# Idle TensorE matmuls in three pauses, and the last outputs and copies in another order, in a binarized convolution with involution on eight cores

## The diff under test

Idle matmuls read a zeroed weight tile and write a PSUM bank that is overwritten later. Ten more run at the start, ten after the spreading of the maxima, fourteen ahead of the first unit and five between the last two rounds of transposes. Group 1 is arranged two units earlier in the program and its outputs come four units earlier. Of the last arranging copies, that of rows 16 to 27 goes from ScalarE to GpSimd, behind its last fold; and the second of the two copies between the last transposes goes from VectorE to ScalarE.

```diff
-WARM, WARM_LAST = 34, 3
+WARM, WARM_MORE, WARM_FIRST, WARM_LAST, WARM_END = 44, 10, 14, 3, 5
...
-              UNITS + 52: (1, 0), UNITS + 54: (1, 1)}
-ARRANGE_AT = {UNITS + 28: 0, UNITS + 46: 1}
+              UNITS + 48: (1, 0), UNITS + 50: (1, 1)}
+ARRANGE_AT = {UNITS + 28: 0, UNITS + 44: 1}
...
@@ gpsimd
+            pool.wait_ge(rows_in, 16 * (EALL - 1))
+            pool.wait_ge(out_ready, out_count(2, 0))
+            to, rows = arranged_rows(2, 16, JY)
+            pool.tensor_copy(to, rows).then_inc(arranged_pool, 1)
@@ scalar, arrange
-                for first, last in ((0, 16), (16, JY)):
+                for first, last in ((0, 16), (16, JY))[0:2 if group < 2 else 1]:
...
             act.wait_ge(last_split, 1)
-            to, split = split_rows(0)
-            act.activation(to, split, ACT.Copy).then_inc(last_turned, 1)
+            for b in range(2):
+                to, split = split_rows(b)
+                act.activation(to, split, ACT.Copy).then_inc(last_turned, 1)
@@ tensor, outputs
-                pe.wait_ge(arranged, 2 * group + 1 + (first + 2 * blocks > 16))
+                if group == 2:
+                    pe.wait_ge(arranged, 2 * group + 1)
+                    pe.wait_ge(arranged_pool, 1)
+                else:
+                    pe.wait_ge(arranged, 2 * group + 1 + (first + 2 * blocks > 16))
...
             keep_warm(WARM, Obank[1])
             spread_maxima()
+            keep_warm(WARM_MORE, Obank[1])
...
             pe.wait_ge(sel_read_dve, 1)
+            turn("unit", 0, 0)
+            keep_warm(WARM_FIRST, bank("unit", 0, 0)[:, 0])
...
             split_last()
+            keep_warm(WARM_END, Obank[EALL % 2])
             last_outputs()
@@ vector
-            def turn_last():
-
-                dve.wait_ge(last_split, 1)
-                to, split = split_rows(1)
-                dve.tensor_copy(to, split).then_inc(last_turned, 1)
...
             added(2, 0)
-            turn_last()
```

More of the change, by code:

```diff
@@ L266, in build @@
         stored = sem("stored")
+        arranged_pool = sem("arranged_pool")
         last_gathered = sem("last_gathered")
```

## The computation

```python
def _L0_conv_ref(x, weight, scale):                    # 3x3, 64 -> 64 channels
    y = conv(sign(x), sign(weight), padding=1)
    return y * scale[None, :, None, None]

def _L1_conv_ref(x, ...):                              # involution, 7x7, 16 groups of 4 channels
    r = relu(batch_norm(w_r @ x + b_reduce))           # 64 -> 16 channels
    ker = w_s @ r + b_span                             # 49 taps x 16 groups per pixel
    for ki in range(7):
        for kj in range(7):
            out = out + xp[:, :, :, ki:ki + H, kj:kj + W] * ker[:, :, ki * 7 + kj][:, :, None]
    return out

x = x + _L0_conv_ref(_gn(x), ...)                      # x: (32, 64, 56, 56); _gn: group norm, 32 groups
x = x + _L1_conv_ref(_gn(x), ...)
```

## Baseline

| | us |
|---|---|
| median of 3 runs | 232.86 (232.66 to 233.07) |
| profiled execution, its own time | 234.45 |
| span of its slowest core (core 5) | 232.7 |
| spans of the eight cores | 226.4 to 232.7 |
| mean granted TensorE clock of the cores | 0.968 (core 5) to 0.985 (core 4) |
| busy on core 5: TensorE, VectorE, GpSimd, ScalarE | 212.3, 183.1, 140.1, 62.2 |

### Profiler output for the unedited kernel

One profiled execution on the slowest core, in us unless ns is written; L12 is line 12 of the kernel. 1 busy time (PEld: TensorE's weight loads), 2 busy tenths in 40 slices (PEclk: granted clock), 3 DMA queues, 4 the chain that ended last, 5 costly groups with the idle time before them and its releaser, 6 DMA issues.

```text
span 232.7 us, 5324 instructions; the slowest of 8 cores (226.4 to 232.7 us)
## 1 busy us (share of the span) xinstructions
PE 212.3 (91%) x2219; PEld 107.5 (46%) x2219; DVE 183.1 (79%) x230; ACT 62.2 (27%) x72; POOL 140.1 (60%) x160
## 2 busy tenths in 40 slices
PE   7769999995499699999979999999999999999992
PEld 3324457651243245556525444444444445454551
DVE  2585889943199999994559989899898999989944
ACT  4061667254000572124240101001011510061231
POOL 5055024000077697777257999999999994689600
PEclk9967999999799999999999999999999999999996
DMA  5991083929996597395699999979697633073133
GB/s 134 278 304 36 19 190 72 239 55 284 334 301 278 151 322 285 118 339 238 229 210 269 357 305 391 287 247 344 144 315 242 208 79 82 1 318 79 42 158 120
DMA packets 14520, 48.88 MB, mean 210 GB/s; under 512 B 1726, under 2 KB 7279, under 8 KB 14319
## 3 DMA queue, kind: packets, MB, share of 16 engines
q1 hardware_dynamic: 8400, 40.48, 53.8%
q10 hardware_dynamic: 6096, 8.06, 13.2%
HBM read 34.87 MB, written 12.48 MB: 204 GB/s over the span
## 4 chain that ended last, share of the span: by engine, by line
POOL 41%; PE 20%; DMA 11%; issue 11%; DVE 10%; ACT 4%; SPq 1%; ACTq 1%; POOLq 0%; DVEq 0%
POOL folded L587 41%; PE ybank L776 6%; PE ybank L875 6%; DVE prod L1184 5%; DMA patches<-parts_dram 4%; DMA xs<-x_dram 3%; DMA parts_dram<-parts 3%; PE obank L906 3%; ACT parts L650 2%; PE ybank L955 2%; PE obank L890 1%; ACT xn L633 1%; DVE xs L1198 1%; ACT wspan L672 1%; ACTq L656 1%
## 5 line engine op out<-in xcount | busy, mean ns | idle before, releaser
L587 POOL TENSOR_TENSOR folded<-prod 128x448 f32<-128x448 f32 x111 | 126.5, 1150 | 57.2 <-DVE prod L1184 54.5
L1184 DVE TENSOR_TENSOR prod<-ybank,relu 128x896 f32<-128x896 f32 x112 | 122.4, 1103 | 22.9 <-PE ybank L875 13.3
L875 PE MATMUL ybank<-patches,wspan 120*64 120x448 f16 x896 | 95.1, 360 | 9.8 <-DMA patches<-parts_dram 5.4
L875 PEld LDWEIGHTS ybank<-patches,wspan 120*64 120x64 f16 x896 | 47.0, 111 | 59.9 <-DVE prod L1184 23.2
L681 ACT ACTIVATE osb<-obank,alpha 128x448 f32<-128x448 f32 x13 | 8.2, 633 | 83.1 <-PE obank L906 55.2
L906 PE MATMUL obank<-folded,esum 128*32 128x448 f32 x222 | 24.1, 545 | 0.0
L890 PE MATMUL obank<-patches,wbias 120*32 120x448 f16 x448 | 23.8, 354 | 0.0
L776 PE MATMUL ybank<-signs,convw 128*128 128x448 bf16 x63 | 15.0, 407 | 2.2 <-ACT signs L621 2.2
L890 PEld LDWEIGHTS obank<-patches,wbias 120*32 120x32 f16 x448 | 10.7, 96 | 11.5 <-issue 4.3
L666 ACT ACTIVATE relu<-ybank,red_bias,red_scale 64x392 f32<-64x392 f32 x16 | 11.7, 729 | 15.7 <-PE ybank L856 15.4
L856 PE MATMUL ybank<-xn,wred 64*32 64x196 f32 x256 | 14.7, 589 | 0.0
(11 more groups left out here) (117 smaller groups left out, 133.4 us busy)
## 6 DMA issues: line engine op xcount, KB each, us to landing
patches<-parts_dram SPq DMA_DIRECT2D x28, 960.0 KB, 10.3
xs<-x_dram SPq DMA_DIRECT2D x8, 392.0 KB, 8.1
parts_dram<-parts SPq DMA_DIRECT2D x3, 1024.0 KB, 8.3
sums_dram<-osb ACTq DMA_DIRECT2D x13, 224.0 KB, 6.2
signs<-sums_dram ACTq DMA_DIRECT2D x13, 224.0 KB, 5.6
out_dram<-xs SPq DMA_DIRECT2D x2, 896.0 KB, 3.6
parts_dram<-parts ACTq DMA_DIRECT2D x3, 512.0 KB, 5.6
blocks<-signs SPq DMA_DIRECT2D x4, 290.0 KB, 4.7
```

What stands on the lines that cost most here:

```text
L587: pool.tensor_tensor(folded[:, u % FOLDED, :], prod[:, u % 2, 0, :], prod[:, u % 2, 1, :], ALU.add).then_inc(fold_done, 1)
L875: mm = pe.matmul(bank("unit", p, n)[64 * t:64 * t + 64, h, 0:N], wspan[0:ROWS, stack, 2 * gp + t, h, :], of_group(e, stack, 2 * gp + t), s ...
L1184: dve.tensor_tensor(prod[:, u % 2].rearrange("m h (n c) -> m h n c", c=GC), bank("unit", p, n)[:, :, 0:N].rearrange("m h (n c) -> m h n c" ...
```

## Expected

One chain of TensorE, ScalarE, VectorE and DMA, including the convolution of pair 0, was taken to set the time until the first unit. Terms: -2.6 - 1.2 - 0.4 + 0.5 = -3.7 us, so 229.2 us, range 226.9 to 231.6.

## Measured

The edit saved 1.2% of the run time.

| | before | after |
|---|---|---|
| median, us (range) | 232.97 (232.66 to 233.16) | 230.79 (230.66 to 230.87) |
| profiled execution, its own time | 234.45 | 230.66 |
| span of its slowest core | 232.7 | 228.9 (core 1) |
| mean span of the eight cores in it | 229.9 | 227.3 |

The kernel after takes 0.9884 of the time before, with an interval of 0.9854 to 0.9915. One execution of the four after took 235.01 us, its core 3 taking 4.2 us longer than any other core, and counts as slow: it is in neither the range nor the ratio. The medians are 2.2 us apart, a ratio of 0.9906, which lies inside that interval. The two profiled executions are 3.8 us apart, in part because the profiled one of before was 1.5 us above its median: a reading of its slowest core is a reading of a bad draw.

What follows compares the result with a forecast made beforehand.

Steps and rivals of the forecast that it cites:

- The main term: Convolution of pair 0: twenty more idle matmuls keep the clock at 2.4 GHz, 15 slow matmuls save 2.8 us, less 0.2: -2.6 us.
- the end: Last transposes and arranging copies: 0 for group 1's order, -0.4 us for warm clock and ScalarE's copies, +0.5 us for GpSimd's copy.
- That the saving reaches the end: From convolution to first unit: all of the convolution's -2.6 us lies on the chain that sets the time.
- the rival that DMA would hold the first unit at 61 us: Patches still at 61 us, clock falls all the same, GpSimd's copy adds 1.9 us: 234.8 us; slower was given 0.07.
- The first unit at the full clock: First 16 tap matmuls, 3.21 us: fourteen idle matmuls ahead save 1.5 us, VectorE can take up about 1.2: -1.2 us.
- GpSimd's copy: 1536 elements a partition behind the last fold: 2.3 us, ending at 223.7 us ahead of the transposes; +0.5 us in the sum.
- a doubled price: GpSimd's copy, with finer pieces, may take twice the 2.3 us and hold up the last transposes by 1.9 us.
- Moving group 1's outputs: At the end TensorE is busy throughout, so the order of group 1 moves work and removes none: 0.

## Afterwards

### Why the prediction was right, and where its terms were off

The prediction was 229.2 us with a range of 226.9 to 231.6; measured were 230.79 us, 2.2 us under the kernel before instead of 3.7. The direction and the main cause were right, and the result lies near the upper end of the range. The main term was somewhat too large, one step failed, the end was put too low, and the terms do not simply add up on the slowest core.

**The main cause: the convolution of pair 0 runs at 2.4 GHz.** With the twenty new idle matmuls at the start alone the kernel took 0.990 (0.9867 to 0.9933) of the time before, -2.3 us, as much as the whole change (0.9884 and 0.9916 in two timings). In the trace of the whole change the granted clock from 15 to 20 us is 1.00 instead of 0.51, and the 63 matmuls take 12.2 us on every core. Before, on the slowest core, TensorE had stood idle from 10.3 us on, but for two tiny matmuls, when the clock fell; now idle matmuls run until 14.9 us. The Trainium skill, "TensorE: Matmul & The Clock Gate", Part 1, says of this clock that "the default state is throttled, and activity releases the throttle"; the trace agrees, with 0.51 behind the pause and 1.00 where the idle matmuls fill it.

**The size of that term.** It was put at 2.6 us, from the slowest core of one execution, where the convolution took 14.96 us. Over the eight cores it took 13.8 to 15.0, 14.4 in the mean, as the clock was low for different lengths of time. So the mean saving is 2.2 us in the convolution and 2.1 at the start of the normalization. The Trainium skill, the same page, "Terms", puts the loss at the time at the low clock times one half; this trace agrees on the slowest core, whose matmuls ran at 0.50 from 14.2 to 19.9 us: half of 5.7 us is 2.8, against 2.7 measured.

**That the saving reaches the end.** The prediction let it pass in full through the writing and reading back of the patches, and named as the rival that DMA would hold the first unit at 61 us. It didn't: with the start alone the first tap matmul came at 57.2 us in the mean instead of 59.3, and the kernel was 2.3 us shorter. The DMA stage lasts about as long as before (16.5 us in the mean from VectorE's last split of the image to the first tap matmul, against 16.7) and begins earlier. But not all of it reaches the end of every core. In the traces of this run and of the kernel before, 2.1 us at the first tap matmul became 1.8 at the first product, as six cores instead of three met it at the low clock, and 1.45 at the end of the span; in the four executions that were timed the mean span of the cores fell by 1.3 us. The slowest core gained more than the mean. In the trace of before three of the four cores with the longest convolutions (14.8 to 15.0 us) were among the four slowest, and this difference between the cores is gone; that this is the reason is read from one execution and not tested.

**The first unit at the full clock, put at -1.2 us.** This step failed. It was true of the core that was read, where the first product came 1.75 us behind the first tap matmul. But on five of the eight cores the clock had not yet fallen, and it was 0.98 us there already; the mean gain at the first product is 0.3 us. The changed kernel without these fourteen idle matmuls took 0.9911 (0.988 to 0.9941) of the time before, and in two timings with them 0.9884 and 0.9916: a difference of +0.1 to -0.6 us, not told apart from nothing. The mean span of the cores, against the kernel before, was -2.0 us with them and -1.7 without, so 0.3 us is again the size.

**The end, put at +0.1 us.** GpSimd's copy cost nothing: 1536 elements a partition took 1.46 us, 0.95 ns each, where the rate of a cast of 256 had suggested 2.3 us and a doubled price was allowed for. (At that doubled price it would have ended at 226.0 us, 1.8 us behind 224.21 and not 1.9.) It ended before the transposes. Moving group 1's outputs was neutral as forecast: 1.1 us more between the first product and the last fold in the kernel with them than in the one without, and about as much less behind it. The last transposes took 0.68 us instead of 1.07, and the copies ahead of them no longer queue behind VectorE's addition. In the trace the end is some 0.7 us shorter; the end alone took 0.9979 (0.9954 to 1.0005) of the time before, -0.5 us. No run tells its pieces apart (the five idle matmuls, the copies, the order).

**That the terms add up.** On the slowest core they fall short. Alone, the start gave 2.3 us; everything but the start gave 1.5 us; the whole gave 2.0 to 2.7 us, not 3.8. And the start with the first unit, without the end, took 0.9906 (0.9874 to 0.9939) of the time before, no more than the whole. In the mean span of the cores they nearly add up: 1.3 and 1.0 us alone, 2.0 together. The traces show two things that go against the sum. With the start alone the first unit was at the low clock on six of eight cores (three before), so it differs from execution to execution which cores meet it. And in the kernel after, on two cores, the span ended 3.8 to 4.0 us behind the last addition instead of 2.4, one of them the slowest core; that is 0.4 us in the mean over the cores. On these two a packet of the instruction queue (q8, 0.02 MB) lies behind the last addition, and on the other six none does. The same holds in the eight traces together: six of 64 cores have such a packet there, and their ends took 3.1 to 4.3 us; the other 58 have none and took 2.3 to 2.7. All six are in kernels with both the twenty and the fourteen new idle matmuls, so with the most instructions for TensorE. That the longer program puts this packet on the last store fits all of this, but no run isolated it, and how much of the missing 1.5 us it is stays open.

**The number that was started from.** All terms were read from the slowest core of a profiled execution of 234.45 us, 1.5 us above the median. That trace shows the gain of its unlucky core: the 3.8 us between the two traces are close to the 3.7 of the forecast by chance, while the mean over the eight cores fell by 2.6 us, and in the executions with which it was timed again on another chip, by 2.0 us (229.5 to 227.5).

### What to carry to other kernels

Look at the granted clock over every pause of TensorE whose end lies on the critical path: pauses of 3.9 to 5.4 us in front of 12 us of matmuls cost 1.6 to 2.7 us a core here, and twenty matmuls on zeros removed that. Read such a cost on all cores, not on the slowest of one execution: of a cost that every core has (the convolution, 2.2 us in the mean) 2.3 us came off the slowest core and 1.3 off the mean, and one that only some have (the first unit) was worth a fraction of what the slowest core showed. Where the kernel's time is that of the slowest core, look at the mean of the cores too, which tells small parts apart sooner. Time the parts together as well as alone: here they fell short of their sum on the slowest core.

### What the runs showed that I had not expected

- GpSimd copied 32 partitions of 1536 f32, regrouped in runs of 4, in 1.46 us on all eight cores of the kernel after: 0.95 ns an element, where its cast of 256 from f32 to f16 took 0.39 us, 1.5 ns an element.
- The time from the end of TensorE's work to the fall of its clock differs from pause to pause and from core to core. On core 5 of the kernel before the clock was still 1.00 five microseconds into the pause ahead of the first unit (it fell at 60.9 us, work had ended at 55.7), but at the end of the kernel it fell at about 228.1 us, 1.0 us behind the transposes. A longer pause did not cost more: ahead of the convolution, before, the three cores with pauses of 5.1 to 5.4 us had convolutions of 13.8 to 14.0 us, and the core with 3.9 us had 14.96.
- In the profiled execution of the kernel after all eight cores ran at a mean granted clock of 0.993 to 1.000, with TensorE, idle matmuls included, busy 94% of the span on the slowest.
